# Cross attention with a sigmoid gate, in split fp32: probabilities stacked on VectorE before the transpose, and the queues around batch 0 reordered

### What is the reference?

```python
qp = q @ Wq + bq;  kp = k @ Wk + bk;  vp = v @ Wv + bv      # q = x, k = v = ctx
w = softmax(einsum('bqd,bkd->bqk', qp, kp) / sqrt(512))
x = einsum('bqk,bkd->bqd', w, vp)
gate = concatenate((qp, x), -1) @ Wg + bg
out = x * mask[..., None] * sigmoid(gate) + q
```

### Which lines change?

1. prob has 128 columns per tile; VectorE fills the last 32 with a third product (`prob_twice` counts two per batch). The transpose gives 128 rows, and ScalarE copies all in one instruction; the copy at L553 and the semaphore wT_top are gone.
2. The rests of wg2 are shared: chunks 0 and 2 on VectorE, 1 and 3 on GpSimd. TensorE waits for them chunk by chunk. ScalarE rounds vT of tile 0 before wg2.
3. GpSimd makes the rests of batch 0's xT in two pieces, at k = 7 and k = 8.
4. VectorE's memset and `softmax_max(0)` stand before the last vg_f, and ScalarE's `exps(0)` before the last rounding of vg_f.
5. In batch 0 alone, ScalarE runs `high_probs` before the rounding of the next xT.

```diff
-        prob = sb("prob", D0 + 6272, [P, T, TOP])
+        prob = sb("prob", D0 + 6272, [P, T, P])
...
-                if k == 1:
-                    pe.wait_ge(wg2_lo, C)
                 pe.wait_ge(job_drained, J["vT", k - 1] + 1)
-                for half in range(2):
-                    last = products(ps[0:n, :], lambda s, c: vT[(k - 1) % 2][:, s, c, 0:n], lambda s, c: wg2[:, s, c, :],
-                                    range(half * C // 2, (half + 1) * C // 2))
-                    if half == 0 and k == KT:
+                for c in range(C):
+                    if k == 1:
+                        pe.wait_ge(wg2_lo[c % 2], c // 2 + 1)
+                    if c == C // 2 and k == KT:
                         turn_scores(0)
+                    last = products(ps[0:n, :], lambda s, c: vT[(k - 1) % 2][:, s, c, 0:n], lambda s, c: wg2[:, s, c, :], (c,))
...
-                pe.wait_ge(prob_twice, b + 1)
+                pe.wait_ge(prob_twice, 2 * (b + 1))
...
-                    last = pe.transpose(turn_ps[0:TOP, t * P:(t + 1) * P], prob[:, t, :], ident[:, :])
+                    last = pe.transpose(turn_ps[:, t * P:(t + 1) * P], prob[:, t, :], ident[:, :])
...
+            vT_hi_of(0)
             act.wait_ge(wg2_in, 16)
...
+                if k == KT:
+                    exps(0)
...
-                act.activation(wT[0:TOP, 0, :], turn_ps[0:TOP, :], ACT.Copy).then_inc(wT_top, 1)
-                act.wait_ge(wT_top, b + 1)
-                act.activation(wT[TOP:P, 0, :], wT[0:Q, 0, :], ACT.Copy).then_inc(wTa_made, 1)
+                act.activation(wT[:, 0, :], turn_ps[:, :], ACT.Copy).then_inc(wTa_made, 1)
+                act.wait_ge(wTa_made, b + 1)
                 act.activation(wT[TOP:P, 1, :], wT[Q:2 * Q, 0, :], ACT.Copy).then_inc(wTb_made, 1)
...
+                if b == 0:
+                    high_probs(b)
                 if more:
                     xT_hi_of(b + 1)
-                high_probs(b)
+                if b:
+                    high_probs(b)
...
+                if k == 1:
+                    for c in range(0, C, 2):
+                        lo(wg2[:, LO, c], wg2_raw[:, c], wg2[:, HI, c], wg2_hi, c + 1, wg2_lo[0])
...
                 if k == KT:
                     add_sb(0)
+                    dve.wait_ge(job_done, J["v", KT - 1] + 1)
+                    dve.memset(f32(wT[2 * Q:TOP, 1, :]), 0.0).then_inc(wT_zeroed, 1)
+                    softmax_max(0)
...
+                dve.tensor_tensor(prob[:, :, TOP:P], expd[:, :, 0:Q], rinv[:, :].unsqueeze(2).broadcast_to([P, T, Q]), ALU.mult).then_inc(prob_twice, 1)
...
-            for c in range(C):
+            for c in range(1, C, 2):
                 pool.wait_ge(wg2_hi, c + 1)
-                lo(wg2[:, LO, c], wg2_raw[:, c], wg2[:, HI, c], wg2_lo)
+                lo(wg2[:, LO, c], wg2_raw[:, c], wg2[:, HI, c], wg2_lo[1])
...
-                if k == 7:
-                    xT_lo_of(0)
+                if k in (7, 8):
+                    xT_lo_of(0, range((k - 7) * C // 2, (k - 6) * C // 2))
```

More of the change, by code:

```diff
@@ L166, in build @@
         ctxT_hi, ctxT_lo = sem("ctxT_hi"), sem("ctxT_lo")
-        wv_hi, wv_lo, wg2_hi, wg2_lo = sem("wv_hi"), sem("wv_lo"), sem("wg2_hi"), sem("wg2_lo")
+        wv_hi, wv_lo, wg2_hi, wg2_lo = sem("wv_hi"), sem("wv_lo"), sem("wg2_hi"), [sem(f"wg2_lo{i}") for i in range(2)]
         job_done, job_hi, job_drained = sem("job_done"), sem("job_hi"), sem("job_drained")
@@ L176, in build @@
         prob_twice, turned = sem("prob_twice"), sem("turned")
-        wT_zeroed, wT_top, wTa_made, wTb_made, wT_lo = sem("wT_zeroed"), sem("wT_top"), sem("wTa_made"), sem("wTb_made"), sem("wT_lo")
+        wT_zeroed, wTa_made, wTb_made, wT_lo = sem("wT_zeroed"), sem("wTa_made"), sem("wTb_made"), sem("wT_lo")
         gate_done, attn_done = sem("gate_done"), sem("attn_done")
@@ L488, in xT_hi_of, with exps @@
                     act.activation(xT[b % 2][:, HI, c], x_raw[:, c], ACT.Copy).then_inc(xT_hi, 1)
+            def exps(b):
+                act.wait_ge(shift_made, b + 1)
+                act.activation(expd[:, :, :], shifted[:, :, :], ACT.Exp, scale=SCALE).then_inc(exp_made, 1)
             for c in range(C):
@@ L514, in _, with vT_hi_of @@
                         hi(wv[:, HI, c], wv_raw[:, c], wv_hi)
+            def vT_hi_of(k):
+                n = KROWS[k]
+                ps = bank[bank_of(J["vT", k])][:, :].rearrange("p (c k) -> p c k", c=C)
+                job_hi_of(("vT", k), vT[k % 2][:, HI, :, 0:n], ps[:, :, 0:n])
+            vT_hi_of(0)
             act.wait_ge(wg2_in, 16)
@@ L519, in _ @@
             for k in range(KT + 1):
[L520 to L523, removed]
+                if k >= 2:
+                    vT_hi_of(k - 1)
                 if k < KT:
@@ L531, in _ @@
                     act.wait_ge(dots_made, DOT["sb", 15] + 1)
-                    act.wait_ge(wg2_lo, C)
+                    for i in range(2):
+                        act.wait_ge(wg2_lo[i], C // 2)
                     xT_hi_of(0)
+                if k == KT:
+                    exps(0)
                 if k >= 1:
@@ L539, in _ @@
                     hi(v_st[(k - 1) % 2][0:n, HI, D:2 * D], vg_f[0:n, :], vg_hi)
-            def exps(b):
-                act.wait_ge(shift_made, b + 1)
-                act.activation(expd[:, :, :], shifted[:, :, :], ACT.Exp, scale=SCALE).then_inc(exp_made, 1)
             def high_probs(b):
@@ L566, in tanh_tile @@
                 act.activation(tanh_sb[:, n % 2, :], gate_ps[n % 3][:, :], ACT.Tanh, scale=0.5).then_inc(tanh_made, 1)
-            exps(0)
             for b in range(B):
                 more = b + 1 < B
+                if b == 0:
+                    high_probs(b)
                 if more:
                     xT_hi_of(b + 1)
-                high_probs(b)
+                if b:
+                    high_probs(b)
                 tanh_tile(b, 0)
@@ L604, in add_sb, with softmax_max @@
                 dve.tensor_scalar(sT[:, :], sT_ps[0:S, :], sb_c[:, b:b + 1], None, ALU.add).then_inc(sT_made, 1)
+            def softmax_max(b):
+                sc = score_ps[:, 0:T * S].rearrange("p (t k) -> p t k", t=T)
+                dve.wait_ge(scores_done, b + 1)
+                dve.tensor_reduce(rowmax[:, :], sc, AX.X, ALU.max).then_inc(max_made, 1)
+                dve.wait_ge(max_made, b + 1)
+                dve.tensor_tensor(shifted[:, :, :], sc, rowmax[:, :].unsqueeze(2).broadcast_to([P, T, S]), ALU.subtract).then_inc(shift_made, 1)
             def add_bv(k):
@@ L683, in _ @@
                     dve.wait_ge(sb_made, 1)
[L685 to L690, removed]
             def softmax_rest(b):
@@ L701, in softmax_rest @@
                 dve.tensor_tensor(prob[:, :, S:TOP], expd[:, :, DUP:S], rinv[:, :].unsqueeze(2).broadcast_to([P, T, TOP - S]), ALU.mult).then_inc(prob_twice, 1)
+                dve.tensor_tensor(prob[:, :, TOP:P], expd[:, :, 0:Q], rinv[:, :].unsqueeze(2).broadcast_to([P, T, Q]), ALU.mult).then_inc(prob_twice, 1)
             def low_probs(b):
-                dve.wait_ge(wT_top, b + 1)
+                dve.wait_ge(wTa_made, b + 1)
                 dve.tensor_tensor(wT[0:S, 1, :], turn_ps[0:S, :], f32(wT[0:S, 0, :]), ALU.subtract).then_inc(wT_lo, 1)
@@ L725, in output @@
                                          x_rows[b % 2][:, t, :], ALU.mult, ALU.add).then_inc(out_made, 1)
-            dve.wait_ge(job_done, J["v", KT - 1] + 1)
-            dve.memset(f32(wT[2 * Q:TOP, 1, :]), 0.0).then_inc(wT_zeroed, 1)
-            softmax_max(0)
             softmax_rest(0)
@@ L753, in lo, with xT_lo_of @@
                 pool.tensor_tensor(dst, src, f32(hi_), ALU.subtract).then_inc(made, 1)
-            def xT_lo_of(b):
-                for c in range(C):
+            def xT_lo_of(b, chunks=range(C)):
+                for c in chunks:
                     pool.wait_ge(xT_hi, b * C + c + 1)
```

### What did one profiled run look like?

How to read it: one execution, slowest core, us unless ns; L and a number is a source line. 1 busy time by engine, 2 the same in 40 slices (tenths; PEclk the granted TensorE clock), 3 DMA queues, 4 the chain that set the end, 5 groups by cost and what they waited for, 6 DMA issues and landing times.

```text
span 431.5 us, 5269 instructions
## 1 busy us (share of the span) xinstructions
PE 413.2 (96%) x1876; PEld 326.6 (76%) x1876; DVE 224.8 (52%) x386; ACT 154.8 (36%) x267; POOL 126.4 (29%) x98
## 2 busy tenths in 40 slices
PE   7999988999993999999999999999999999999995
PEld 4879966888672777777777777777777777777774
DVE  3786535556541455454554736455454554736453
ACT  4644231234313153332514325153332514325131
POOL 0004135445834050431505234050431505234000
PEclk9999998999999999999999999999999999999999
DMA  7975432468499487769577686867769577685312
GB/s 269 382 295 205 144 83 111 183 193 288 164 268 307 135 261 240 216 218 277 177 238 215 225 252 211 257 197 232 220 210 284 176 239 204 235 254 203 123 50 97
DMA packets 43445, 92.10 MB, mean 213 GB/s; under 512 B 5292, under 2 KB 5292, under 8 KB 42780
## 3 DMA queue, kind: packets, MB, share of 16 engines
q1 hardware_dynamic: 42844, 90.73, 64.9%
q10 hardware_dynamic: 576, 1.05, 0.6%
HBM read 64.75 MB, written 27.00 MB: 213 GB/s over the span
## 4 chain that ended last, share of the span: by engine, by line
PE 87%; DMA 4%; POOL 3%; DVE 2%; ACT 2%; issue 1%; SPq 1%; DVEq 0%
PE bank L425 40%; PE bank L325 29%; PE bank L448 4%; PE bank L449 4%; PE bank L456 3%; PE bank L455 3%; DMA x_raw<-in_xT 3%; PE bank L437 2%; POOL xT L753 1%; POOL wg L753 1%; DMA wqT_raw<-in_wqT 1%; PE bank L395 1%; PE bank L377 1%; POOL v_st L753 0%; DVE ctxT L585 0%
## 5 line engine op out<-in xcount | busy, mean ns | idle before, releaser
L425 PE MATMUL bank<-wqg,xT 128*128 128x512 f32 x768 | 192.2, 396 | 0.0
L425 PEld LDWEIGHTS bank<-wqg,xT 128*128 128x128 f32 x768 | 142.7, 189 | 30.3
L753 POOL TENSOR_TENSOR xT<-x_raw,xT 128x512 fp32r<-128x512 f32 x64 | 87.4, 1396 | 188.6 <-ACT xT L488 188.6
L713 DVE SCALAR_TENSOR_TENSOR prod_sb<-tanh_sb,bank 128x512 f32<-128x512 f32 x64 | 43.9, 686 | 77.7 <-ACT tanh_sb L566 77.7
L566 ACT ACTIVATE tanh_sb<-bank 128x512 f32<-128x512 f32 x64 | 38.3, 599 | 119.8 <-PE bank L449 119.8
L724 DVE SCALAR_TENSOR_TENSOR out_sb<-prod_sb,half_mask,x_rows 128x512 f32<-128x512 f32 x64 | 56.8, 887 | 1.7
L325 PE MATMUL bank<-xT,mt 128*77 128x512 f32 x192 | 47.1, 394 | 0.0
L325 PEld LDWEIGHTS bank<-xT,mt 128*77 128x77 f32 x192 | 27.9, 146 | 15.7
L488 ACT ACTIVATE xT<-x_raw 128x512 fp32r<-128x512 f32 x64 | 35.3, 622 | 5.2 <-DMA x_raw<-in_xT 5.2
L325 PE MATMUL bank<-wg,vT 128*128 128x512 f32 (+1 forms) x120 | 31.0, 408 | 4.5 <-POOL wg L753 3.6
L448 PE MATMUL bank<-v_ext,wT 128*128 128x512 f32 x64 | 26.6, 415 | 5.5 <-ACT wT L554 5.5
(11 more groups left out here) (73 smaller groups left out, 365.7 us busy)
## 6 DMA issues: line engine op xcount, KB each, us to landing
x_raw<-in_xT SPq DMA_DIRECT2D x64, 256.0 KB, 9.7
x_rows<-in_x SPq DMA_DIRECT2D x64, 256.0 KB, 4.9
out_y<-out_sb SPq DMA_DIRECT2D x64, 256.0 KB, 3.5
v_ext<-v_dram SPq DMA_DIRECT2D x32, 308.0 KB
v_dram<-v_st SPq DMA_DIRECT2D x18, 512.0 KB, 3.3
v_ext<-v_dram SPq DMA_DIRECT2D x16, 180.0 KB
ctxT_raw<-in_ctxT SPq DMA_DIRECT2D x4, 624.0 KB, 11.0
ctx_rows<-in_ctx SPq DMA_DIRECT2D x4, 616.0 KB
```

The lines of the kernel that those rows point to most:

```text
L425: pe.matmul(gate_ps[n % 3][:, :], xT[b % 2][:, s, c, q], wqg[:, m, c, :], start=(c == 0 and (s, m) == PRODUCTS[0]), stop=False)
L713: dve.scalar_tensor_tensor(prod_sb[:, n % 2, :], tanh_sb[:, n % 2, :], 1.0, attn_ps[n % 2][:, :], ALU.add, ALU.mult).then_inc(prod_made, 1)
L753: pool.tensor_tensor(dst, src, f32(hi_), ALU.subtract).then_inc(made, 1)
```

### How long did it take before?

| | us |
|---|---|
| three timed runs | 432.0, 435.47, 435.5 (median 435.47) |
| profiled execution | 433.39 |
| its span in the profile | 431.5 |
| TensorE busy | 413.2 (96% of the span) |
| VectorE, ScalarE, GpSimd busy | 224.8, 154.8, 126.4 |
| DMA | 92.10 MB, mean 213 GB/s |

### Faster or slower?

Faster: a run takes 1.4% less time than it did.

| | before | after |
|---|---|---|
| timed runs, us | 432.0, 434.94, 435.47, 435.5 | 427.5, 428.0, 428.03, 428.75 |
| median | 435.21 | 428.01 |
| profiled execution, its span | 433.39, 431.5 | 428.75, 427.0 |

The ratio is 0.9857, with a 95% interval from 0.9818 to 0.9896: 1.4% faster, which is 6.2 us. The means say the same: 434.26 over the five executions before, the profiled one among them, and 428.07 over the four after (there the profiled one is the 428.75). The medians of these few values are 7.2 us apart, the two profiled executions 4.6. The forecast was 424.0.

The account below looks back on a forecast made before the run. TensorE was busy without a gap from 145.0 to 423.3 us, so only waits could be won back, there and at three earlier places. Terms 3.2 + 1.1 + 0.9 + 4.8 = 10.0 off a 434.1 mean: 424.0, range 419.5 to 430.0.

Parts of the forecast that it names:

- Gate weight: Second gate weight in the preparation: shared rests and chunkwise waits start gate value 1 earlier; 3.2 us, bounds 0 and 5.5.
- The alternative by the Trainium skill: Second gate weight: VectorE two-input and GpSimd instructions exclude each other, so the part gives 2.6 in place of 3.2.
- The run of four cut in two: End of the preparation: splitting GpSimd's xT rests removes TensorE's 0.90 hole; 1.1 us, bounds 0.9 and 2.0.
- Batch 0: From softmax to batch 1's score transposes: earlier softmax and wT copy, but the store's landing governs; 0.9 us, bounds -0.5 and 3.5.
- 144.50 less the 4.3 of the first two parts: 140.2: Batch 0: the store to v_dram lands, and tanh of tile 0 starts, earlier by the first two parts' gain.
- 8 products at half clock: Before batch 1's score transposes: TensorE arrives at 143.4 at full clock, 145.0 at half; 144.7 taken.
- Steady batches: First wT product: one ScalarE copy fewer cuts the wait from 0.37 to 0.04; 15 x 0.32 = 4.8 us.
- the one on the ports: Rival at the gate weight: VectorE and GpSimd port conflicts cut its gain to 0 to 1.5, about 426.5 us; chance 0.12.
- the steady wait "half stays": Rival in steady batches: VectorE's wT rest replaces the copy; half the wait stays, 2.4 less gain, 426.4 us; chance 0.12.
- The landing moved less, not further: Rival in batch 0: the landing moves further, the store through 3 us earlier, giving 421.0 us; chance 0.12.
- Slower: Rival in steady batches: VectorE's two-input instructions wait until GpSimd's whole run of four ends; 456 us, chance 0.03.

Follow-up runs that it names:

- the cut loads: The changed kernel with each v_ext load whose rows are no multiple of 16 issued in two pieces: 421.47 us, ratio 0.9727.
- its order undone: The changed kernel with part 5 taken out, so ScalarE rounds the next xT before high_probs in batch 0 too: 428.82 us, ratio 0.9885.
- its tiles moved: The changed kernel with out_sb, tanh_sb and prod_sb laid over wg2 in place of v_st: 422.41 us, ratio 0.9743.
- part 2 alone: The kernel before with wg2's rests shared, waits chunk by chunk and vT rounded first: 432.04 us, ratio 0.9953.
- both edits together: The changed kernel with out_sb, tanh_sb and prod_sb moved off v_st and the v_ext loads cut: 419.85 us, ratio 0.9668.
- the best version: The changed kernel with tiles moved off v_st, v_ext loads cut and all rests of wg2 on VectorE: 418.38 us, ratio 0.9637.

### Why was the prediction right, and where it wasn't?

Direction and order of size were right: faster, the measured 428.0 inside the range from 419.5 to 430.0, 6.2 us by the ratio (7.2 by the medians) where 10.0 were forecast. By its steps:

*Gate weight: 3.2 forecast, 2.67 measured.* The chain was right to the instruction; late was GpSimd's rest of tile 0, as forecast. The size was off because I took only 0.2 off the 3.4 for the two engines' slowing each other. GpSimd's two rests took 3.14 where I had 2.7, and the rest behind them 1.72 where I had 1.3. The alternative by the Trainium skill, "SBUF — State Buffer", section "SBUF: two separate sides", came to 2.6, and the trace agrees with it: 1.51 in place of 0.68 for a subtraction begun 0.48 into one of GpSimd's. The run with all rests on VectorE doesn't decide it.

*The run of four cut in two: 1.1 forecast, 1.06 measured* (the score products moved by 3.73, less 2.67).

*Batch 0: 0.9 forecast, about -0.8 measured* (2.96 at the score transposes, less 3.73), and -1.9 three microseconds later, where tile 3's L448 starts. Right was the step that mattered most: the landing of the last store governs, not ScalarE's queue. Wrong was "144.50 less the 4.3 of the first two parts: 140.2": it landed for 141.98. I had let the landing move by the whole lead of TensorE; the v_ext loads moved by 3.06 (120.25 to 117.19), and the queue behind them took 24.8 instead of 24.3. I also didn't see that v_ext itself would be waited for, 1.13. The Trainium skill, "DMA: Bandwidth & Descriptors", section "Why a DMA increments its semaphore by 16 and not by 1", gives the rule by which 77 rows go over 11 engines and 19 over one; the cut loads agree, with 18.7 in place of 24.8 for the same bytes.

*The clock after it.* I allowed for 8 products at half clock (to 145.0, of which 144.7 was taken). The low clock went on past the score transposes, 0.64 over 145 to 151: 2.80 from them to the next L448 (146.93 to 149.73), where full speed gives 1.68 (the same pair of the kernel before, 149.89 to 151.57). That is 1.1 more, which no step of mine had.

*Steady batches: 4.8 forecast, 0.175 x 15 = 2.6 measured* (a period of 18.32 where 18.18 was forecast). This is the largest error of a step, and it is a reading. The weight load before the wT product did lose its idle of 0.33, as forecast. But when it was late, its matmul followed 0.03 behind it (232.60, 232.63); on time, it stands 0.23 ahead of its matmul (229.72, 229.95 in the steady batch of the changed kernel). So 0.20 of the 0.33 was slack that the weight load gives back. What TensorE pays is the distance between matmul starts: 2.65 to 2.51 and 0.31 to 0.23, 0.22 in sum, and 0.18 by the period. Nothing came in place of the wait; the new product took 0.28 (forecast 0.29) and stayed hidden.

By the profiled executions: 2.67 + 1.06 - 1.9 + 2.6 = 4.4, against 4.5 of span. All timed executions give 6.2. The other 1.8 are in line with the clock: the executions of one kernel differ in how long it stays low. Of the 26 further runs of the kernel before, the six with a mean granted clock of 0.992 took 432.8 to 434.4, the seven with 0.986 434.9 to 435.7. The profiled execution before was among the faster ones (0.992, 433.39), that of the changed kernel was slower than all others (0.991, 428.75; the others 0.992 to 0.994). How the 1.8 us divide over the holds isn't shown, since only profiled executions have a clock by stretches.

So the nearness of the forecast is partly luck. The steps as measured, 4.4 from the 434.1 that I started from, would give 429.7, just inside the range; no step of mine had the rest.

Of the rivals, the one on the ports came true in small part (0.5 us less than forecast, where it had 1.7 or more), the steady wait "half stays" in size (2.2 less, for its 2.4) though not in mechanism. The landing moved less, not further. Slower was not seen, nor its mechanism: out_sb inside GpSimd's run takes 1.17 to 1.20, once 1.69 (1.37 to 1.41 before).

### What carries over to other kernels?

Price a wait in a busy TensorE stretch by the starts of the matmuls around it, against the same pair in a place without a wait; the idle of the weight load contains slack that costs nothing. When a wait goes, follow every semaphore to the next use of the same memory: here a tile laid over a store's source tied tanh to a transfer's landing, and moving it gave 5.6 us, where the new order of ScalarE's queue in front of that wait was worth 0.8, not clear of noise. And look at a lone busy DMA engine before you count bytes: three row counts that don't divide by 16 (77, 45 and 19) cost 6 us of landing.

### What did the runs show of the hardware?

- Two engines on one job were slower than one: four subtractions of 128x512 took VectorE 2.49 alone, and VectorE and GpSimd together 3.5 (61.59 to 65.13). GpSimd is the slower engine for it (1.36 each in its run of four before, VectorE 0.68 for a single one), and each was stretched beside the other: VectorE's second took 1.51, GpSimd's two 3.14.
- A hold of 1.57 or 1.59 us before the same transposes left the granted clock over 68 to 73 us at 1.00 in four profiled executions (the changed kernel, its order undone, its tiles moved, its loads cut) and at 0.66 and 0.68 in two (part 2 alone, both edits together); with part 2 alone 12 products then took 4.58, in the changed kernel 3.04. All eight holds of 3.31 to 7.60 us were followed by a low clock, for a varying time. A version without long holds gains twice: its runs are faster and lie closer together (0.3 us in the best version, 2.7 in each group of 13 runs of the kernel before).
